# Chunked cross-attention on one core: q and V written densely, and DMAs that fill the zero-padded stationary tiles

### What does this kernel compute?

```python
# x, ctx: (16, 256, 2048); mask: (16, 1, 2048), all ones here; 8 heads of 32; chunks of 64 tokens
q, k, v = (ctx^T @ W.T + b for W, b in (Wq, Wk, Wv))      # reshaped to (N, 32 chunks, 64, 8 heads, 32)
scores = einsum('bnqhd,bnkhd->bnhqk', q, k) / sqrt(32) + where(mask > 0, 0, -1e9)
out = einsum('bnhqk,bnkhd->bnqhd', softmax(scores), v).reshape(N, T, C) @ W_out.T + b_out
out = out.transpose(0, 2, 1) * mask + x
result = (out - mean_T(out)) * rsqrt(var_T(out) + 1e-5)   # over the 2048 tokens
```

### What does the change do?

q and V go into dense tiles, 128 partitions in one instruction for each part: q_dense (part, token of the chunk, chunk, half of the channels) and v_dense (one for each half unit: chunk pair, channel, half of the heads, part). DMAs of SyncE's queue then copy the two blocks of q (2 DMAs per unit, runs of 2 KB in each partition) and of V (4 DMAs per half unit, runs of 256 bytes) into q_sb and v_sb, whose inner order changed with it: TensorE's stationary tile reads q with 16 elements between its columns and V with 4, where before they lay side by side. TensorE, VectorE and ScalarE wait for these DMAs in place of the engines that wrote the tiles. The q and k projections and the split of the context start one step sooner, the context load too. One y_sb buffer remains of two, and four of the output tiles lie over weight tiles that are no longer read or in one tile of their own (three of them in w_t).

```diff
-FIRST = -12
+FIRST = -13
-        q_sb = [sb(f"q_sb{i}", [P, 2, G, CU, 2 * CHUNK], F16) for i in range(2)]
+        q_dense = sb("q_dense", [P, 2, CHUNK, CU, G], F16)
+        q_sb = [sb(f"q_sb{i}", [P, 2, 2 * CHUNK, CU, G], F16) for i in range(2)]
-        v_sb = [sb(f"v_sb{i}", [P, 2, CU, 4 * 2 * CHUNK], F16) for i in range(2)]
+        v_dense = [sb(f"v_dense{i}", [P, 2, P, G, 2], F16) for i in range(2)]
+        v_sb = [sb(f"v_sb{i}", [P, CU, 2 * P, 2 * G], F16) for i in range(2)]
-        y_sb = [sb(f"y_sb{i}", [P, UNIT], F32) for i in range(2)]
+        y_sb = sb("y_sb", [P, UNIT], F32)
         def qk_of(at, lag=0):
-            return at.item(-5 + lag, 1, SB, UNITS * 4)
+            return at.item(-6 + lag, 1, SB, UNITS * 4)
+        def q_part(part, g):
+            return q_dense[:, part, :, :, g].rearrange("p t c -> p c t")
+        def v_part(half, part):
+            return v_dense[half][:, :, :, :, part].rearrange("p a x g -> p a g x")
+        def v_place(chunk):
+            half, a, ab = chunk // 4, chunk // 2 % 2, chunk % 2
+            return 4 * ab + 2 * half + a
         def ctx_split_of(at, lag=0):
-            return at.item(-7 + lag, 4, UB, UNITS)
+            return at.item(-8 + lag, 4, UB, UNITS)
# SyncE
+                if j is not None and j % 4 == 3:
+                    spread_q = v = j // 4
+                    waits += [(q_lo_done, UB * G, (v + 1) * G, 1), (scored, SB, (v - 1) * SU, 1)]
+                if spread_q is not None:
+                    for up in range(2):
+                        rows = slice(64 * up, 64 * up + 64)
+                        cols = slice(CHUNK * up, CHUNK * up + CHUNK)
+                        sp.dma_start(q_sb[v % 2][rows, :, cols, :, :].rearrange("p s t c g -> p s (t c g)"),
+                                     q_dense[rows, :, :, :, :].rearrange("p s t c g -> p s (t c g)")) \
+                          .then_inc(q_spread[v % 2], 16)
+                w = v_of(at, 2)
+                if w is not None:
+                    wait(sp, at, v_lo_done, SB // 2, w + 1)
+                    wait(sp, at, attended, SB, 2 * (w - 4) + 2)
+                    for ab in range(2):
+                        for slot in range(2):
+                            src = v_dense[half][64 * ab:64 * ab + 64, :, :, :, :] \
+                                .rearrange("p a (l y) g s -> p (a l) (y g s)", l=2)[:, :, P * slot:P * slot + P]
+                            first = v_place(4 * half + ab)
+                            dst = v_sb[v % 2][64 * slot:64 * slot + 64, first:first + 2, :, :] \
+                                .rearrange("p c (l y) s -> p (c l) (y s)", l=2)[:, :, P * slot:P * slot + P]
+                            sp.dma_start(dst, src).then_inc(v_spread[half], 16)
# ScalarE
-                    for last, (dst, src) in v_moves(v, half, HI):
-                        ins = nc.scalar.activation(dst, src, ACT.Copy)
+                    wait(act, at, v_spread[half], UB, v, 16 * 4)
+                    nc.scalar.activation(v_part(half, HI), v_bank(), ACT.Copy).then_inc(v_hi_done, 1)
-                        for up in range(2):
-                            ins = nc.scalar.activation(q_sb[...], qk_bank[rows, :]..., ACT.Identity, bias=...)
+                        wait(act, at, q_spread[(v - 1) % 2], UB // 2, (v + 1) // 2, 16 * 2)
+                        nc.scalar.activation(q_part(HI, g), q_bank(), ACT.Identity, bias=q_bias[:, g:g + 1])
# VectorE
-                    for up in range(2):
-                        ins = dve.scalar_tensor_tensor(out=q_sb[...], in0=qk_bank[rows, :]..., in1=q_sb[...], ...)
+                    dve.scalar_tensor_tensor(out=q_part(LO, g), in0=q_bank(), scalar=q_bias[:, g:g + 1],
+                                             in1=q_part(HI, g), op0=ALU.add, op1=ALU.subtract).then_inc(q_lo_done, 1)
-                    for (last, (dst, src)), (_, (hi, _)) in zip(v_moves(v, half, LO), v_moves(v, half, HI)):
-                        ins = dve.tensor_tensor(dst, src, hi, ALU.subtract)
+                    dve.tensor_tensor(v_part(half, LO), v_bank(), v_part(half, HI), ALU.subtract).then_inc(v_lo_done, 1)
# TensorE
-                        wait(pe, at, q_lo_done, UB * G, (v + 1) * G)
+                        wait(pe, at, q_spread[v % 2], UB // 2, v // 2 + 1, 16 * 2)
-                                    dst, q_sb[v % 2][:, a, g, chunk, :],
+                                    dst, q_sb[v % 2][:, a, :, chunk, g],
-                        wait(pe, at, v_lo_done, SB // 2, 2 * v + q // 2 + 1)
+                        wait(pe, at, v_spread[q // 2], UB, v + 1, 16 * 4)
-                              v_sb[v % 2][:, part, chunk, vcol:vcol + P], pt[r % 2][...]
+                              v_sb[v % 2][:, v_place(chunk), 64 * low:64 * low + P, 2 * g + part], pt[r % 2][...]
```

More of the change, by code:

```diff
@@ L171, in build @@
         shift = sb("shift", [P, G], F32)
-        out_tiles = [sb(f"out_sb{i}", [P, UNIT], F32)[:, :] for i in range(UB * G // 2)]
+        out_tiles = [sb("out_sb0", [P, UNIT], F32)[:, :]]
+        out_tiles += [w_t[:, 4 * m:4 * m + 4, :].rearrange("p a c -> p (a c)") for m in range(1, 4)]
         out_tiles += [w_rows[:, 2 * i:2 * i + 2, :].rearrange("p a c -> p (a c)") for i in range(UB * G // 2)]
@@ L196, in build @@
         k_spread = [sem(f"k_spread{i}") for i in range(2)]
+        q_spread = [sem(f"q_spread{i}") for i in range(2)]
+        v_spread = [sem(f"v_spread{i}") for i in range(2)]
         stored = [sem(f"stored{i}") for i in range(UB * G)]
@@ L230, in qk_of, with q_bank @@
         def qk_of(at, lag=0):
-            return at.item(-5 + lag, 1, SB, UNITS * 4)
+            return at.item(-6 + lag, 1, SB, UNITS * 4)
+        def q_part(part, g):
+            return q_dense[:, part, :, :, g].rearrange("p t c -> p c t")
+        def q_bank():
+            return qk_bank[:, :].rearrange("p (c t) -> p c t", t=CHUNK)
         def v_of(at, lag=0):
@@ L246, in ctx_load_of @@
         def ctx_load_of(at):
-            return at.item(-12, 4, UB, UNITS)
+            return at.item(-13, 4, UB, UNITS)
         def ctx_split_of(at, lag=0):
-            return at.item(-7 + lag, 4, UB, UNITS)
+            return at.item(-8 + lag, 4, UB, UNITS)
         def mask_load_of(at):
@@ L274, in o_tile, with v_bank @@
             return o_bank[h % 2][:, :].rearrange("p (g t) -> p g t", g=G)
[L276 to L286, removed]
+        def v_part(half, part):
+            return v_dense[half][:, :, :, :, part].rearrange("p a x g -> p a g x")
+        def v_bank():
+            return vy_bank[:, :].rearrange("p (a g x) -> p a g x", a=2, g=G)
+        def v_place(chunk):
+            half, a, ab = chunk // 4, chunk // 2 % 2, chunk % 2
+            return 4 * ab + 2 * half + a
         block = es.enter_context(nc.Block())
@@ L325, in step @@
                     waits += [(k_lo_done, UB * G, v * G + g + 1, 1), (scored, SB, (v - 1) * SU, 1)]
+                spread_q = None
+                if j is not None and j % 4 == 3:
+                    spread_q = v = j // 4
+                    if v < 2:
+                        sp.wait_ge(q_zeroed, v + 1)
+                    waits += [(q_lo_done, UB * G, (v + 1) * G, 1), (scored, SB, (v - 1) * SU, 1)]
                 v_ctx, v_mask, v_x = ctx_load_of(at), mask_load_of(at), x_load_of(at)
@@ L342, in step @@
                           .then_inc(k_spread[v % 2], 16)
+                if spread_q is not None:
+                    v = spread_q
+                    for up in range(2):
[4 more added lines that the diff above has]
+                          .then_inc(q_spread[v % 2], 16)
                 if v_ctx is not None and not first_unit(at, v_ctx):
@@ L352, in step @@
                       .then_inc(x_loaded[v % 2], 16)
+                w = v_of(at, 2)
+                if w is not None:
+                    v, half = w // 2, w % 2
+                    if v < 2 and half == 0:
+                        sp.wait_ge(v_zeroed, v + 1)
+                    wait(sp, at, v_lo_done, SB // 2, w + 1)
[8 more added lines that the diff above has]
+                            sp.dma_start(dst, src).then_inc(v_spread[half], 16)
                 bv = out_of(at, 1)
@@ L434, in step @@
                     wait(pool, at, out_done, UB * G, y - UB * G + 1)
-                    pool.tensor_tensor(z_sb[:, v % UB, g, :], y_sb[y % 2][:, :], x_sb[v % 2][:, g, :], ALU.add) \
+                    pool.tensor_tensor(z_sb[:, v % UB, g, :], y_sb[:, :], x_sb[v % 2][:, g, :], ALU.add) \
                         .then_inc(z_done, 1)
@@ L461, in _ @@
                 if k == 1:
-                    split_context(At(0, -7))
+                    split_context(At(0, -8))
             act.wait_ge(b_loaded, 32)
@@ L470, in step @@
                     v, half = w // 2, w % 2
-                    if at.fixed and at.b == 0 and v < 2 and half == 0:
-                        act.wait_ge(v_zeroed, v + 1)
                     wait(act, at, v_proj, SB // 2, w + 1)
```

(26 more changed lines are left out.)

### What does the profiler show before the change?

One profiled execution on the slowest core, in us unless ns is written; L12 is line 12 of the kernel. 1 busy time (PEld: TensorE's weight loads), 2 busy tenths in 40 slices (PEclk: granted clock), 3 DMA queues, 4 the chain that ended last, 5 costly groups with the idle time before them and its releaser, 6 DMA issues.

```text
span 1390.9 us, 37612 instructions
## 1 busy us (share of the span) xinstructions
PE 1304.6 (94%) x14360; PEld 1087.9 (78%) x14360; DVE 1244.4 (89%) x2349; ACT 1124.5 (81%) x2058; POOL 983.4 (71%) x907
## 2 busy tenths in 40 slices
PE   5799999999999999999999999999999999999983
PEld 4688888887887888888888888888788788788872
DVE  5789999999999999999999999999999999999982
ACT  3688887978879887887978879887887978788773
POOL 3376776777777777767777777777777777677764
PEclk7999999999999999999999999999999999999997
DMA  3323343433424334442533434343442533443232
GB/s 98 80 72 102 104 127 99 125 115 104 152 80 143 108 99 123 123 130 77 162 96 89 150 96 131 103 121 108 117 152 62 162 107 80 143 121 112 81 115 75
DMA packets 105746, 154.49 MB, mean 111 GB/s; under 512 B 14432, under 2 KB 48224, under 8 KB 105568
## 3 DMA queue, kind: packets, MB, share of 16 engines
q1 hardware_dynamic: 105568, 152.10, 37.2%
HBM read 84.94 MB, written 33.55 MB: 85 GB/s over the span
## 4 chain that ended last, share of the span: by engine, by line
PE 48%; ACT 23%; DVE 17%; issue 9%; POOL 1%; DMA 0%; ACTq 0%; DVEq 0%; SPq 0%; POOLq 0%
PE qk_bank L687 18%; PE vy_bank L757 7%; PE o_bank L779 6%; ACT v_sb L477 6%; DVE v_sb L631 6%; PE vy_bank L687 6%; PE s_bank L712 5%; DVE q_sb L589 4%; PE t_bank L726 4%; ACT pt_hi L543 3%; ACT k_dense L517 3%; ACT out_sb L488 2%; DVE stats L642 2%; DVE row_max L575 2%; ACT q_sb L526 2%
## 5 line engine op out<-in xcount | busy, mean ns | idle before, releaser
L435 POOL TENSOR_TENSOR z_sb<-y_sb,x_sb 128x512 f32<-128x512 f32 x128 | 165.3, 1292 | 188.4 <-DVE y_sb L603 188.4
L393 POOL TENSOR_TENSOR probs<-probs,row_inv 128x512 f32<-128x512 f32 x256 | 267.6, 1045 | 7.5 <-DVE row_inv L625 7.4
L631 DVE TENSOR_TENSOR v_sb<-vy_bank,v_sb 64x256 f16<-64x256 f32 x512 | 216.1, 422 | 60.2 <-ACT v_sb L477 55.1
L505 ACT ACTIVATE probs<-probs 128x512 f32<-128x512 f32 x256 | 161.7, 631 | 130.2 <-DVE probs L612 127.7
L425 POOL TENSOR_TENSOR ctx_lo<-ctx_raw,ctx_hi 128x512 fp32r<-128x512 f32 x128 | 162.0, 1287 | 125.5 <-ACT ctx_hi L451 125.5
L779 PEld LDWEIGHTS o_bank<-pt_hi,v_sb 128*128 128x128 f16 x4096 | 186.6, 98 | 45.6 <-issue 33.8
L779 PE MATMUL o_bank<-pt_hi,v_sb 128*128 128x64 f16 x4096 | 216.7, 194 | 5.1 <-DVE pt_lo L618 3.4
L526 ACT ACTIVATE q_sb<-qk_bank,q_bias 64x512 f16<-64x512 f32 x256 | 173.6, 678 | 59.1 <-PE qk_bank L687 56.9
L712 PEld LDWEIGHTS s_bank<-k_sb,q_sb 128*128 128x128 f16 x3072 | 194.2, 98 | 30.5 <-issue 0.5
L712 PE MATMUL s_bank<-k_sb,q_sb 128*128 128x128 f16 x3072 | 214.1, 219 | 0.0
L687 PE MATMUL qk_bank<-ctx_hi,w_hi 128*128 128x512 f32 x512 | 185.6, 444 | 27.9 <-DVE q_sb L589 21.7
(11 more groups left out here) (67 smaller groups left out, 2818.7 us busy)
## 6 DMA issues: line engine op xcount, KB each, us to landing
ctx_raw<-in_ctx_dram SPq DMA_DIRECT2D x64, 512.0 KB, 4.9
k_sb<-k_dense SPq DMA_DIRECT2D x512, 64.0 KB, 2.6
x_sb<-in_x_dram SPq DMA_DIRECT2D x64, 512.0 KB, 5.4
mask<-in_mask_Bx1x_ff_dram SPq DMA_DIRECT2D x64, 256.0 KB, 4.6
out_dram<-out_sb SPq DMA_DIRECT2D x64, 256.0 KB, 5.1
out_dram<-w_rows SPq DMA_DIRECT2D x64, 256.0 KB, 6.5
w_rows<-in_L_xattn_W_in_dram SPq DMA_DIRECT2D x3, 256.0 KB, 5.6
w_rows<-in_L_xattn_W_out_dram SPq DMA_DIRECT2D x1, 256.0 KB, 6.4
```

The source lines that it names most:

```text
L393: pool.tensor_tensor(p3, p3, inv, ALU.mult).then_inc(normed, 1)
L435: pool.tensor_tensor(z_sb[:, v % UB, g, :], y_sb[y % 2][:, :], x_sb[v % 2][:, g, :], ALU.add) \
L631: ins = dve.tensor_tensor(dst, src, hi, ALU.subtract)
```

### How long did it take before?

| | |
|---|---|
| median of 3 runs | 1392.3 us (1387.44 to 1393.08) |
| profiled execution | 1393.66 us, its span 1390.9 us |
| mean granted TensorE clock | 0.983 of full speed |
| busy: PE, PEld, DVE, ACT, POOL | 94%, 78%, 89%, 81%, 71% of the span |
| chain that ended last | PE 48%, ACT 23%, DVE 17%, issue 9%, POOL 1%, DMA 0% |
| DMA queue of SyncE | 105568 packets, 152.10 MB, 37.2% of 16 engines' span |

### What did the forecast say?

With some 3 us per unit leaving ScalarE and VectorE, TensorE was to become the limit. Of its 59 us over 256 steps about 40 were expected: 1392 - 40 = 1352 us, range 1318 to 1400.

### What happened to the run time?

Slower: a run takes 14.5% more time than it did.

The changed kernel takes 1593.32 us (median of 4 runs, 1592.0 to 1593.9), the one before 1392.43 us; the ratio is 1.145 (95% interval 1.142 to 1.148). It is slower by 201 us, 3.1 us for each of the 64 units. The mean granted TensorE clock was 0.983 of full speed before and 0.988 after, so the clock is not the reason.

A forecast was written before the change was run, and what follows sets the result against it.

The forecast's parts named there:

- the price of the dense instructions: ScalarE and VectorE, q and V: about 683 and 748 ns each; ScalarE 5.7 to 2.7 us, VectorE 6.4 to 2.9 per unit.
- The rival that came true: Strided writes as long as the two replaced, or stationary tiles loading too slowly to hide: 1392 us or more, chance 0.12.
- TensorE's step: Chain stretch staying on TensorE: 4.92 us a step against 5.15, so 59 us less over 256 steps.
- the copies' latency: Copies of q and V: they lie several steps ahead of their use, so their latency should not show.
- Gaps marked "issue": On TensorE: these gaps remain, so about 40 of the 59 us were expected.
- Strided stationary tiles: TensorE's tile loads: too slow to hide behind matmuls, gain lost, 1392 us or more; chance 0.12 shared with strided writes.
- The DMA queue: Rival: 256-byte packets at 1.4 times the 78 ns mean need 107% of the span, about 1490 us, chance 0.12.
- small packets: DMA queue: 131072 packets of 256 bytes, estimated cheaper than the 78 ns mean, at which the load rises to 89%.
- The 16-byte line: q's columns, 32 bytes apart: one hit per 16-byte line where the skill asks two for full speed; price not shown.

### Why was the prediction wrong?

**The main cause.** The change halves the q instructions, but each one writes its 512 16-bit elements 32 bytes apart, and so takes 2.52 us on ScalarE and 2.43 us on VectorE, where the two instructions it replaces took 1.36 and 1.50 us together. ScalarE's and VectorE's instruction stand one after the other between two projections that share one PSUM bank. A turn of that circle (projection, high part, low part, next projection), of which a unit has two, takes 6.5 us or more, where a step took 5.15 us before, and TensorE's wait at the bank grew from 22 to 188 us over the run. With q's elements written side by side and all else as changed, the kernel took 1394.6 us in place of 1593.3: 199 of the 201 us.

**The step that failed: the price of the dense instructions.** The forecast was 1352 us: it expected ScalarE and VectorE each to be relieved so far that TensorE alone sets the time. Its sum took the dense instructions at the price of packed ones, which write neighbouring elements, 0.68 to 0.75 us each: V's on VectorE from an instruction of the same shape in the profile, the others from q's instructions of 64 partitions. The shape did not tell the price; the output's access pattern did. ScalarE was to fall from 5.7 to 2.7 us per unit and VectorE from 6.4 to 2.9; they came to 7.8 (2 x 2.52 + 2 x 1.36) and 7.5 us (2 x 2.43 + 2 x 1.33). So the two engines were to gain 3 us or more in each unit and lost 2.1 and 1.1.

**The rival that came true was named, but too cheap and too unlikely.** The forecast said that strided writes might take as long as the two instructions they replace, so that the gain would be lost, and gave this, together with slow loads of the stationary tiles, a chance of 0.12. The q writes took 1.9 times as long on ScalarE and 1.6 times on VectorE. Ahead of the run, the diff showed the distances and no row showed their price. That was a reason for a wide range upward, since q's bank was already a place where TensorE waited.

**TensorE's step was read rightly, but reaching it needed more.** The forecast took 4.92 us as TensorE's step, from a stretch of the chain without waits. With all writes and the reads of the stationary tiles packed (tried with q and V in wrong places), such a stretch took 4.90 us a step. But that kernel took 1371.2 us, 20 less than before and not 40. TensorE waited 42 us for q's copy, though the forecast had said that the copies' latency would not show. It did not show in the changed kernel, where no large wait for a DMA stands; that this is because TensorE came late there is argued, and no run took the wait away. Gaps marked "issue", which were to keep the rest of the gain, are 5% of the chain in the packed kernel, q's copy 10%.

**Strided stationary tiles: a real cost, a minor one.** The forecast put them into one rival with the strided writes. With all writes packed, reading the same number of columns side by side in place of 32 and 8 bytes apart saved 16 us (1387.7 to 1371.2). What they cost in the changed kernel no run shows.

**The DMA queue: wrong rival.** It was to rise to 89% of the span and, if small packets were dear, to set the time at 1490 us. It rose to 52%, and to 64% in the faster kernel with all writes and reads packed. The 157696 added packets, the forecast's 147456 and 16 more for each of the 640 new DMAs, took (0.522 x 1591.1 - 0.372 x 1390.9) x 16 / 157696 = 32 ns each, not the mean of 78 ns of before. That small packets are cheaper had been said ahead without a row for it, so that this came true is luck. With the copies cut to a few bytes the kernel took 1592.7 us: in the changed kernel their traffic cost nothing.

**The 16-byte line.** The Trainium skill ("SBUF — State Buffer", Door 1: The DMA port swizzle) says that full speed needs at least two accesses in each 16-byte line. The runs agree that the line counts: 16 and 32 bytes apart cost the same, 2.5 to 2.7 us. But two accesses in a line were not enough for full speed here: 8 bytes apart, two elements in a line, took 1.36 us against 0.60 packed, and 4 bytes, four in a line, 0.86 against 0.69. The measurement decides.

**Left open.** One y buffer in place of two and the earlier projections were not run alone. The kernel of 1394.6 us has both, so they are not the cause of the 201 us; what they cost or gave by themselves is not shown. Nor is a kernel with packed writes that puts every element of q and V in its right place: the packed ones here only show the price.

### What carries over to other kernels?

Before merging two instructions into one, look at the distance between the elements that the merged one writes, and price it by that: with half as many q instructions the kernel was 201 us slower while their elements lay 32 bytes apart, and 2 to 4 us slower with neighbours together. If a layout has to be turned, let the engines write packed runs and give the distance to the side that pays least for it: TensorE read columns 8 or 32 bytes apart for 0.18 us a step, while the writers paid up to 1.8 us for each instruction. An instruction between two users of one buffer adds its whole length to their turn (2.5 and 2.5 of 6.5 us here). So when the profile has no price for such an instruction, find that price first.

### What did the runs show of the hardware?

For 512 16-bit elements in each of 128 partitions, read from PSUM, ScalarE's q instruction took 0.69 us packed, 0.86 us at 4 bytes, 2.67 at 16 and 2.52 at 32; the V copy took 0.60 packed and 1.36 at 8. VectorE took 0.75, 0.85, 2.53 and 2.43 for q, and 0.67 and 1.33 for V. (The values at 4 and 16 bytes are single instructions.) ScalarE only writes at the distance, VectorE also reads one operand so, and no dearer. At 8, 16 and 32 bytes ScalarE goes to a 16-byte line 256, 512 and 512 times, which makes 4.9 to 5.3 ns each time, an estimate from 1.36, 2.67 and 2.52 us.

The slow write seems to reach into the next instruction. In the changed kernel VectorE's subtraction right behind a q instruction starts 0.39 us before that one ends and takes 0.90 us, against 0.68 elsewhere (VectorE's timeline, start, us):

```profile
711.86 0.68 DVE L635 TENSOR_TENSOR probs<-s_bank,row_max 128x512 f32<-128x512 f32 x1
...
716.58 2.47 DVE L616 SCALAR_TENSOR_TENSOR q_dense<-qk_bank,q_bias,q_dense 128x512 f16<-128x512 f32 x1 [2.18 <-ACT q_dense L558]
718.66 0.90 DVE L635 TENSOR_TENSOR probs<-s_bank,row_max 128x512 f32<-128x512 f32 x1
```

TensorE's weight loads show the distance as well: 98 ns packed, 118 ns at 8 bytes, 148 ns at 32 bytes. The rows of before, then those of the changed kernel, window 600 to 950 us:

```profile
L712 PEld LDWEIGHTS s_bank<-k_sb,q_sb 128*128 128x128 f16 x804 | 50.6, 98 | 7.9
...
L779 PEld LDWEIGHTS o_bank<-pt_hi,v_sb 128*128 128x128 f16 x1076 | 48.8, 98 | 10.8 <-issue 9.3
```

```profile
L732 PEld LDWEIGHTS s_bank<-k_sb,q_sb 128*128 128x128 f16 x708 | 53.8, 148 | 4.3
...
L798 PEld LDWEIGHTS o_bank<-pt_hi,v_sb 128*128 128x128 f16 x944 | 49.7, 118 | 9.4 <-issue 8.2
```

Over the 24 loads of V and 12 of q in a step this is 1.08 us more, of which 0.18 us showed on TensorE's chain: the rest was hidden behind the matmuls.
